# GpSimd normalising by add and multiply with means negated beforehand, and a new table of steps

### What is the reference?

```python
def _layernorm(x, axis=-1, eps=1e-05):
    m = jnp.mean(x, axis=axis, keepdims=True)
    v = jnp.var(x, axis=axis, keepdims=True)
    return (x - m) / jnp.sqrt(v + eps)
...
    x = x + _L0_attn_a_ref(_layernorm(x, axis=-1), ...)   # retention: ternary weights, cumulative sum over tokens, rms norm
    x = x + _L0_ffn_ref(_layernorm(x, axis=-1), ...)      # token shift, r * (relu(k)^2 Wv)
    x = x + _L0_attn_b_ref(_layernorm(x, axis=-1), ...)   # causal attention, 16 heads of 8 channels, ALiBi
    x = x + _L0_ffn_ref(_layernorm(x, axis=-1), ...)
```

### Which lines change?

`normalise` took the mean from each element and multiplied by the reciprocal deviation, in one instruction a tile with both numbers from a column of the partition. Now GpSimd first writes the negated means of the four tiles (one more small instruction, between the two of `deviation`), and `normalise` adds them and multiplies. VectorE's normalisations use the same form and the same negated means. The semaphore `norm` counts four signals for a sequence instead of three. The tables of steps are new throughout, and so is the one of the products that nothing reads (its counts sum to 163 before and 164 after).

```diff
 SLOT_STEP = {
-    "mask 0": 9,
-    "mask 1": 15,
-    "mask 2": 15,
-    "mask 3": 15,
+    "mask 0": 11,
+    "mask 1": 14,
+    "mask 2": 14,
+    "mask 3": 14,
...
 SP_STEP = {
-    "parts q": 6,
-    "parts k": 14,
-    "operand rows 0": 14,
-    "operand rows 1": 20,
-    "operand rows 2": 18,
-    "operand rows 3": 31,
-    "load": 24,
+    "parts q": 8,
+    "parts k": 16,
+    "operand rows 0": 19,
+    "operand rows 1": 29,
+    "operand rows 2": 24,
+    "operand rows 3": 22,
+    "load": 21,
...
 POOL_STEP = {
-    "normalise retention": 2,
+    "normalise retention": 1,
...
-    "normalise ffn1": 16,
+    "normalise ffn1": 19,
...
-    "normalise attention": -5,
+    "normalise attention": -6,
...
     "normalise ffn2": 15,
...
 PE_STEP = {
     "turn retention": 5,
...
     "turn ffn1": 24,
...
-    "turn attention": 1,
+    "turn attention": 0,
...
-    "turn ffn2": 21,
+    "turn ffn2": 23,
...
 KEEP_BUSY = {
-    "start": 34,
-    "turn weights": 1,
+    "start": 24,
+    "turn weights": 8,
...
+        nmean = {k: sb(f"nmean_{k}", [P, NT]) for k in LN}
...
         def normalise(eng, k, b):
-            reach(eng, norm[k], b, 2, 3)
-            reach(eng, stats[k], b, 2, 2)
+            reach(eng, norm[k], b, 3, 4)
             xn_free(eng, k, b)
             for t in range(NT):
-                last = eng.tensor_scalar(xn[k][:, t, :], SRC[k][b % 2][:, t, :], mv[k][:, t, 0:1], rstd[k][:, t:t + 1],
-                                         ALU.subtract, ALU.mult)
+                last = eng.tensor_scalar(xn[k][:, t, :], SRC[k][b % 2][:, t, :], nmean[k][:, t:t + 1], rstd[k][:, t:t + 1],
+                                         ALU.add, ALU.mult)
             last.then_inc(norm[k], 1)
...
                 pool.tensor_scalar(ve[k][:], mv[k][:, :, 1], 1.0, LN_EPS, ALU.mult, ALU.add).then_inc(norm[k], 1)
-                reach(pool, norm[k], b, 1, 3)
+                pool.tensor_scalar(nmean[k][:], mv[k][:, :, 0], -1.0, 0.0, ALU.mult, ALU.add).then_inc(norm[k], 1)
+                reach(pool, norm[k], b, 2, 4)
                 pool.tensor_tensor(rstd[k][:], ve[k][:], neg_half[:], ALU.pow).then_inc(norm[k], 1)
...
-                reach(pe, norm[k], b, 3, 3)
+                reach(pe, norm[k], b, 4, 4)
```

More of the change, by code:

```diff
@@ L104 @@
 DELAY_STEP = {
[L105 to L112, removed]
+    "retention 0": -39,
+    "retention 1": -57,
+    "retention 2": -11,
+    "ffn1 0": -34,
+    "ffn1 1": -5,
+    "ffn1 2": -8,
+    "attention 0": 15,
+    "attention 1": -7,
     "attention 2": 0,
-    "ffn2 5": 1,
-    "ffn2 6": 11,
-    "ffn2 7": 10,
+    "ffn2 5": 11,
+    "ffn2 6": 1,
+    "ffn2 7": 15,
 }
 POOL_STEP = {
-    "residual bias": 29,
-    "normalise retention": 2,
-    "key times table": 8,
-    "rms power": 15,
-    "normalise ffn1": 16,
-    "token difference ffn1": 25,
+    "residual bias": 25,
+    "normalise retention": 1,
+    "key times table": 12,
+    "rms power": 14,
+    "normalise ffn1": 19,
+    "token difference ffn1": 23,
     "ffn residual ffn1": 34,
-    "normalise attention": -5,
-    "split rest q": 6,
-    "split rest k": 12,
+    "normalise attention": -6,
+    "split rest q": 8,
+    "split rest k": 13,
     "normalise ffn2": 15,
-    "token difference ffn2": 24,
-    "ffn residual ffn2": 31,
+    "token difference ffn2": 22,
+    "ffn residual ffn2": 39,
 }
 ACT_STEP = {
-    "copy turned retention": 6,
-    "copy k": 8,
+    "copy turned retention": 5,
+    "copy k": 9,
     "tanh r": 10,
@@ L139 @@
     "ffn tanh ffn1": 30,
[L140 to L145, removed]
+    "ffn relu ffn1": 31,
+    "square relu ffn1": 32,
+    "copy turned attention": 0,
+    "project q": 3,
+    "project k": 8,
+    "copy v": 9,
     "copy o t": 12,
[L147 to L150, removed]
+    "copy turned ffn2": 23,
+    "ffn tanh ffn2": 28,
+    "ffn relu ffn2": 37,
+    "square relu ffn2": 38,
 }
 DVE_STEP = {
[L153 to L157, removed]
+    "normalise retention": 9,
+    "normalise ffn1": 24,
+    "normalise attention": 7,
+    "normalise ffn2": 20,
+    "statistics retention": -4,
     "scan state": 12,
@@ L160 @@
     "mean square": 15,
[L161 to L164, removed]
+    "retention residual": 18,
+    "mix ffn1": 27,
+    "gate ffn ffn1": 34,
+    "statistics attention": -8,
     "attention residual": 14,
-    "mix ffn2": 25,
-    "gate ffn ffn2": 31,
+    "mix ffn2": 26,
+    "gate ffn ffn2": 40,
 }
@@ L170 @@
     "turn retention": 5,
-    "retention k": 8,
+    "retention k": 9,
     "retention r": 10,
@@ L174 @@
     "sum squares": 17,
-    "retention out": 17,
+    "retention out": 18,
     "turn ffn1": 24,
-    "ffn r ffn1": 29,
-    "ffn k ffn1": 32,
-    "ffn v ffn1": 35,
-    "turn attention": 1,
-    "attention q": 3,
-    "attention k": 7,
+    "ffn r ffn1": 30,
+    "ffn k ffn1": 31,
+    "ffn v ffn1": 34,
+    "turn attention": 0,
+    "attention q": 2,
+    "attention k": 8,
     "attention v": 9,
@@ L185 @@
     "attention out": 14,
-    "turn ffn2": 21,
-    "ffn r ffn2": 27,
-    "ffn k ffn2": 29,
-    "ffn v ffn2": 31,
+    "turn ffn2": 23,
+    "ffn r ffn2": 28,
+    "ffn k ffn2": 37,
+    "ffn v ffn2": 40,
 }
 KEEP_BUSY = {
-    "start": 34,
-    "turn weights": 1,
-    "retention k 0": 5,
-    "sum squares 0": 8,
+    "start": 24,
+    "turn weights": 8,
+    "retention k 0": 9,
+    "sum squares 0": 4,
     "retention out 0": 1,
[L198 to L205, removed]
+    "turn ffn1 0": 12,
+    "ffn r ffn1 0": 2,
+    "ffn v ffn1 0": 11,
+    "turn attention 0": 28,
+    "attention q 0": 3,
+    "first pass 0": 29,
+    "turn heads 7": 2,
+    "attention out 7": 3,
+    "turn ffn2 7": 17,
     "ffn r ffn2 7": 6,
+    "ffn v ffn2 7": 5,
 }
@@ L583, in ffn_residual @@
                     reach(pool, x2b_ready, b - 2)
-                    reach(pool, norm["attention"], b - 2, 3, 3)
+                    reach(pool, norm["attention"], b - 2, 4, 4)
                 pool.tensor_tensor(DST[k][p][:], gated[k][:].rearrange("p (t d) -> p t d", t=NT),
@@ L814, in statistics @@
                 reach(dve, stats[k], b, 1, 2)
-                reach(dve, norm[k], b - 1, 3, 3)
+                reach(dve, norm[k], b - 1, 4, 4)
                 for t in range(NT):
```

### What did one profiled run look like?

One profiled execution on the slowest core, in us unless ns is written; L12 is line 12 of the kernel. 1 busy time (PEld: TensorE's weight loads), 2 busy tenths in 40 slices (PEclk: granted clock), 3 DMA queues, 4 the chain that ended last, 5 costly groups with the idle time before them and its releaser, 6 DMA issues. The chain is left out here.

```text
span 545.7 us, 10037 instructions
## 1 busy us (share of the span) xinstructions
PE 479.7 (88%) x3644; PEld 295.8 (54%) x3644; DVE 370.0 (68%) x902; ACT 291.1 (53%) x542; POOL 324.4 (59%) x415
## 2 busy tenths in 40 slices
PE   8877779789898989799987989798979999999884
PEld 8756475445455645455554646464545555555453
DVE  7425136858679776779497858777677858788422
ACT  4111403356665666466744764466646675776731
POOL 3153773364968486847767585848684666323631
PEclk9879797889999999999999999899999999999998
DMA  8930251530116111510233021401150025000000
GB/s 183 144 55 1 61 162 29 153 102 2 29 31 166 31 30 50 159 38 2 78 90 106 2 69 50 136 2 28 52 146 31 2 80 168 8 22 2 2 21 19
DMA packets 30457, 34.67 MB, mean 64 GB/s; under 512 B 5892, under 2 KB 26756, under 8 KB 30212
## 3 DMA queue, kind: packets, MB, share of 16 engines
q1 hardware_dynamic: 29688, 33.51, 23.9%
q10 hardware_dynamic: 720, 0.53, 0.4%
HBM read 19.07 MB, written 14.68 MB: 62 GB/s over the span
## 5 line engine op out<-in xcount | busy, mean ns | idle before, releaser
L745 ACT ACTIVATE pt<-s_bank 128x512 f32<-128x512 f32 (+1 forms) x352 | 188.5, 559 | 113.8 <-PE s_bank L1200 113.2
L611 POOL TENSOR_SCALAR_AFFINE_SELECT pt<-pt 128x512 f32<-128x512 f32 x128 | 86.2, 683 | 119.8 <-ACT pt L745 119.8
L1200 PE MATMUL s_bank<-q_aug,k_aug 98*128 98x256 bf16 (+3 forms) x512 | 128.4, 304 | 5.9 <-DMA q_aug<-m_rows 4.7
L1170 PE MATMUL s_bank<-k_aug,q_aug 96*128 96x384 bf16 (+3 forms) x512 | 124.6, 305 | 5.7 <-DVE bmax L944 3.4
L944 DVE TENSOR_REDUCE bmax<-s_bank 128x4 f32<-128x512 f32 x128 | 83.4, 683 | 42.6 <-PE s_bank L1180 42.6
L938 DVE TENSOR_REDUCE negm<-s_bank 128x1 f32<-128x512 f32 x128 | 85.2, 683 | 31.8 <-PE s_bank L1180 31.5
L1216 PE MATMUL o_bank<-pt,v_aug 128*32 128x512 f32 (+3 forms) x1024 | 91.8, 454 | 0.0
L1170 PEld LDWEIGHTS s_bank<-k_aug,q_aug 96*128 96x128 bf16 x512 | 45.4, 99 | 69.7 <-issue 33.1
L1180 PE MATMUL s_bank<-mask_b,id_b 128*128 128x256 bf16 (+1 forms) x320 | 81.8, 256 | 0.0
L1200 PEld LDWEIGHTS s_bank<-q_aug,k_aug 98*128 98x128 bf16 x512 | 45.8, 99 | 41.0 <-ACT pt L745 6.5
L940 DVE TENSOR_REDUCE negm<-s_bank 128x2 f32<-128x512 f32 x64 | 41.3, 680 | 7.0 <-PE s_bank L1180 7.0
(11 more groups left out here) (165 smaller groups left out, 728.7 us busy)
## 6 DMA issues: line engine op xcount, KB each, us to landing
q_dram<-qparts SPq DMA_DIRECT2D x48, 128.0 KB, 2.4
k_dram<-kparts SPq DMA_DIRECT2D x48, 128.0 KB, 2.4
q_aug<-q_dram SPq DMA_DIRECT2D x32, 192.0 KB, 3.2
k_aug<-k_dram SPq DMA_DIRECT2D x32, 192.0 KB, 3.6
x_in<-x SPq DMA_DIRECT2D x8, 256.0 KB, 4.7
out<-dx_ffn SPq DMA_DIRECT2D x8, 256.0 KB, 2.5
q_aug<-aug_q SPq DMA_DIRECT2D x2, 768.0 KB
k_aug<-aug_k SPq DMA_DIRECT2D x2, 768.0 KB
```

The costliest lines, as they stand in the source:

```text
L611: pool.affine_select(out=blk, in_=blk, compare_op=ALU.is_ge, fill=0.0, base=0, pattern=[[0, G], [1, P]], channel_multiplier=-1).then_inc(m ...
L745: act.activation(pt[s % 2][:, a:a + n], s2_bank[(g + i) % 2][:, 0:n], ACT.Exp).then_inc(exp_done, 1)
L1170: pe.matmul(bank[:, col:col + n], q_aug[p][0:MROW, head, q * P:(q + 1) * P], k_aug[p][0:MROW, head, 0:n], start=(col == 0), stop=False)
L1200: last = pe.matmul(s2_bank[(g + i) % 2][:, c * w:(c + 1) * w], k_aug[p][0:KROWS, G * g + h, j * P:(j + 1) * P], q_aug[p][0:KROWS, G * g + ...
```

### How fast was the old version?

| | before |
|---|---|
| time, median of 3 (lowest to highest) | 543.4 us (542.59 to 545.75) |
| the profiled execution: its time, its span | 547.48 us, 545.7 us |
| mean granted TensorE clock, share of full speed | 0.959 |
| TensorE busy | 479.7 us (88%) |
| VectorE busy | 370.0 us (68%) |
| GpSimd busy | 324.4 us (59%) |
| ScalarE busy | 291.1 us (53%) |

### What happened to the run time?

Faster: a run takes 3.8% less time than it did.

The changed kernel takes 523.15 us (522.32 to 524.08), against 543.53 us for the kernel before in the same runs: a ratio of 0.962, 95% interval 0.9586 to 0.9654. It is 20.4 us faster. The time lies in the range of the prediction (515 to 546 us); the forecast was a gain of 14 us. Two executions further on, one with the new steps alone and one with an entry put back, were slow ones, over 1.5% above the fastest of the same kernel, and are not in the times given there.

The account below looks back on a forecast made before the run. TensorE, 88% busy, bounds the steady part but waits for GpSimd's normalised tiles; 1.1 us less ahead of 27 turns, at most about 25 us, was counted as 14 us, new steps neutral: 529 us, range 515 to 546 us.

Parts of the forecast that it names:

- Add and multiply will run near 473 ns: GpSimd's normalised tile: add and multiply expected near 473 ns in place of 797 ns, four tiles saving 1.3 us.
- The strongest counter-case: GpSimd's normalisation: two column operands are slow, tiles stay 797 ns, extra instruction costs about 5 us, 549 us; slower: 0.16.
- TensorE's turning is where it shows: TensorE's turning of normalised tiles: it waits for GpSimd 25 times, 29.9 us in all, so the saving acts there.
- A little over half of 25 us will arrive: TensorE's waits for normalised tiles: at most about 25 us could go, a little over half counted, 14 us.
- The discount: TensorE's waits: some shorter than 1.1 us, others stay, next wait met sooner; so about 25 us counted as 14 us.
- the forecast's ceiling of 25 us: TensorE's waits for normalised tiles: with 1.1 us less ahead of each turn, at most about 25 us could go.
- GpSimd is on the path though only 59% busy: GpSimd's normalisations: though busy only 59%, it is on the path at nearly every one of its 27.
- The new steps are neutral, they only reorder: New tables of steps: counted as neutral, only reordering, with about as many products that nothing reads.

### Why the gain was forecast too small, and rightly placed

The main cause of the 20.4 us: GpSimd's normalising instruction takes 447 ns by add and multiply and 797 ns by subtract and multiply. With that alone changed, negating instruction included, the kernel takes 516.65 us in place of 542.51, 25.9 us less; the new steps alone make it 7 to 8 us slower, and together with the new arithmetic they take 5.5 to 6.5 us of its gain back.

**"Add and multiply will run near 473 ns": right.** It was read from one row of the profile before, of a multiply and add of the same shape with one column and one constant. The tile took 447 ns, and changing nothing but subtract into add, with the mean still in its old column, gave the same 447 ns. The strongest counter-case, that two column operands are what is slow, is so refuted.

**"TensorE's turning is where it shows": right.** TensorE waited 29.9 us for normalised tiles before, 5.4 us with the arithmetic alone and 6.8 us with the whole change.

**"A little over half of 25 us will arrive": the term that was mis-sized.** The 14 us stood for 25.9. The discount reasoned from a mean wait of 1.2 us against a saving of 1.1 us at each normalisation: some waits are shorter, some stay, and TensorE meets the next wait sooner. Of the waits 24.5 us went, 29.9 to 5.4, nearly the whole of the forecast's ceiling of 25 us (by its own terms, 25 waits of 1.1 us, the ceiling was 27.5). One reason is that the forecast took the normalisations as if each stood alone. They come in pairs without a pause between, so the second of a pair is ready earlier by both savings. GpSimd's timeline (start us, us, then the instructions) of the kernel before, and of the kernel with the arithmetic alone, at one pair:

```profile
281.21 0.19 POOL L550 TENSOR_SCALAR ve_ffn<-mv_ffn 128x4 f32<-128x4 f32 x1
281.49 1.01 POOL L552 TENSOR_TENSOR rstd_ffn<-ve_ffn,neg_half 128x4 f32<-128x4 f32 x1
282.60 3.14 POOL L412 TENSOR_SCALAR xn_ffn<-x,mv_ffn,rstd_ffn 128x128 f32<-128x128 f32 x4
285.83 0.19 POOL L550 TENSOR_SCALAR ve_ffn<-mv_ffn 128x4 f32<-128x4 f32 x1
286.10 1.03 POOL L552 TENSOR_TENSOR rstd_ffn<-ve_ffn,neg_half 128x4 f32<-128x4 f32 x1
287.24 3.13 POOL L412 TENSOR_SCALAR xn_ffn<-x,mv_ffn,rstd_ffn 128x128 f32<-128x128 f32 x4
290.33 0.64 POOL L611 TENSOR_SCALAR_AFFINE_SELECT pt<-pt 128x512 f32<-128x512 f32 x1
```

```profile
265.55 0.19 POOL L550 TENSOR_SCALAR ve_ffn<-mv_ffn 128x4 f32<-128x4 f32 x1
...
270.71 1.74 POOL L412 TENSOR_SCALAR xn_ffn<-x,nmean_ffn,rstd_ffn 128x128 f32<-128x128 f32 x4
272.40 0.64 POOL L612 TENSOR_SCALAR_AFFINE_SELECT pt<-pt 128x512 f32<-128x512 f32 x1
```

From the first instruction of the pair to the mask behind it: 290.33 - 281.21 = 9.12 us before, 272.40 - 265.55 = 6.85 us after, 2.27 us less, two savings. The first turn had waited 0.74 us and no longer waits; the second had waited 2.21 us and waits 0.88 now. The other pair of each sequence, the attention's and the retention's normalisation, became 2.29 us shorter, and its turns, which had waited 0.76 and 0.78 us, no longer wait.

In a full sequence, one that overlaps with all other stages, the two pairs save 2.27 + 2.29 = 4.56 us of GpSimd's time; the sequence shrank from 59.07 us to 54.83 with the arithmetic alone, 4.24 us, nearly one for one and not a little over half. The windows of two full sequences (before, then arithmetic alone; the stretch and its length, TensorE, its weight loads, VectorE, ScalarE and GpSimd busy, granted clock, DMA share, GB/s) split the 8.48 us:

```profile
238.46:356.59 118.13, 106.03 (x830) 62.61 (x829) 90.09 (x215) 70.95 (x134) 83.44 (x108) 0.99 0.22 62
```

```profile
224.41:334.06 109.65, 103.81 (x830) 62.28 (x829) 89.32 (x215) 70.18 (x134) 73.75 (x115) 1.00 0.24 67
```

TensorE's waits for normalised tiles fell from 9.0 to 1.8 us in this stretch, 7.2 us. Its busy time fell by 2.2 us for the same 830 instructions, at a granted clock of 1.00 after 0.99; other waits grew by about 0.9 us. So TensorE met in other waits about an eighth of what it no longer waited for, where the forecast gave up nearly half. Over the whole run the same products took TensorE 479.7 us before and 470.2 us with the arithmetic alone, at a mean granted clock of 0.959 and 0.974. The difference is smaller in the usual execution of the kernel before, since the profiled one took 547.48 us; but nine others of it were granted 0.966 to 0.971, and the four with the arithmetic alone 0.974 to 0.980: fewer pauses came with a higher clock, a term that the forecast left out.

**"GpSimd is on the path though only 59% busy": right, and more widely than said.** Three unused instructions behind each normalisation, after the signal to TensorE, 1.54 us each time, cost the changed kernel 35.7 us: its masks and next normalisations come later, and a full sequence took 7.3 us more for 6.2 us of added work. Eight of them, 4.7 us, where GpSimd waits 5 us for an exponential, left the full sequence at 55.64 us against 55.68; the kernel as a whole took 9.3 us more, all of it at the start and the end, where GpSimd has no such wait. So it is neither the load nor the chain ahead of the signal alone, but every instruction in a stretch without a pause.

**"The new steps are neutral, they only reorder": wrong.** They cost 5.5 to 6.5 us with the new arithmetic and 7 to 8 us with the old. With the new arithmetic a full sequence takes 55.68 us against 54.83 with the old tables. TensorE's waits for VectorE's maxima grow there from 1.0 to 2.6 us a sequence, while some other waits go. What the traces show at that place: with the new tables, under either arithmetic, the last split of k on GpSimd runs beside VectorE's gating of the state. Timelines, first with the new arithmetic and old tables, then with both new (start us, us, engine; the idle time before it and what ended it in brackets):

```profile
257.25 1.16 POOL L606 TENSOR_TENSOR kparts<-kres,kparts 128x512 bf16<-128x512 f32 x1
...
259.58 0.88 DVE L892 SCALAR_TENSOR_TENSOR kvw<-r_tanh,k_sb 128x512 f32<-128x512 f32 x1
...
261.12 0.39 PE L1171 MATMUL s_bank<-k_aug,q_aug 96*128 96x256 bf16 x2 [0.31 <-DVE negm L939]
```

```profile
259.55 1.95 POOL L608 TENSOR_TENSOR kparts<-kres,kparts 128x512 bf16<-128x512 f32 x1
...
260.64 1.41 DVE L894 SCALAR_TENSOR_TENSOR kvw<-r_tanh,k_sb 128x512 f32<-128x512 f32 x1
...
262.71 0.39 PE L1173 MATMUL s_bank<-k_aug,q_aug 96*128 96x256 bf16 x2 [0.83 <-DVE negm L941]
```

The split took 1.95 us in place of 1.16, the gating 1.41 in place of 0.88, and TensorE waits 0.52 us longer for the maximum behind it. The residual bias beside VectorE's mixing lengthens in the same way, to 1.70 us from 1.27, with 0.8 us of wait of TensorE behind it. The Trainium skill, page "SBUF — State Buffer", section "Who interferes with whom", says that a VectorE instruction with two SBUF inputs contends with a GpSimd instruction that reads SBUF; both of these VectorE instructions have two, and the trace agrees, with the numbers above. What the overlaps cost is not shown: the try to pull them apart, with the key product put back to its old step, only moved the overlap (2.06 us of GpSimd beside 1.41 us of VectorE) and took 524.25 us. And they are not the whole. Of the 6.2 us between the profiled executions with the new and with the old tables, both with the new arithmetic, 3.9 us lie between the second and the seventh residual bias (one instruction of GpSimd a sequence, a ruler on the timeline) and 4.0 us behind the seventh (85.3 us against 81.2), while the start up to the second is 1.8 us shorter. Behind the seventh, TensorE is busy 73.2 us in place of 69.1, and 8.2 in place of 6.5 us of that with products that nothing reads. With the old arithmetic a full sequence takes 61.66 us with the new tables against 59.07: the waits for maxima grow there too, and an addition of 1.28 us that the new tables put between the two normalisations of a pair stands ahead of the second's turn, which waits 1.58 us in place of 0.78. Which entry of the tables costs what stays open.

Two errors of opposite sign, 12 us too little for the arithmetic and some 6 us too little cost for the steps, brought the forecast to within 6 us of the time: that it came so near is luck in part.

### What carries over to other kernels?

An engine that is busy 59% of the time is still the bottleneck in those stretches where its program has no pause: price a change there at its full length, times the instructions in the stretch (here a full sequence gave back 4.24 of 4.56 us), and at nothing where the engine waits anyway. Before discounting a gain, look at the timeline whether the waits follow from one another. Measure a rewritten instruction and a new order apart: here the order took back a fifth to a quarter of what the instruction gave.

### What did the runs show of the hardware?

On GpSimd the same two-operation instruction on 128x128 f32 takes 797 ns when the first operation subtracts and 447 ns when it adds; on VectorE it takes 341 ns either way:

```profile
L412 DVE TENSOR_SCALAR xn_ffn<-x,mv_ffn,rstd_ffn 128x128 f32<-128x128 f32 x12 | 3.3, 341 | 1.7 <-POOL rstd_ffn L552 1.7
```

```profile
L414 DVE TENSOR_SCALAR xn_ffn<-x,nmean_ffn,rstd_ffn 128x128 f32<-128x128 f32 x12 | 3.3, 342 | 2.2 <-POOL rstd_ffn L555 2.2
```

The first row is of the kernel before, the second of the one after. Subtracting is not slow on GpSimd in every form: its subtraction over 128x512 (`dx_ffn`, both inputs from one tile) took 1037 ns, its additions of the same shape 1269 ns. The Trainium skill, page "GPSIMD Engine Reference", section "4.1 Engine selection", calls element-by-element work of two inputs about twice as slow there as on VectorE, and of one input roughly at line rate. The instruction here has one tile as input beside its two columns. It took 447 / 342 = 1.3 times VectorE's time when it adds, not far from that, and 797 / 341 = 2.3 times when it subtracts, where the measurement decides.
